# A copy out of PSUM in softmax attention, moved from VectorE to ScalarE

**Trace summary.** How to read it: one execution, slowest core, us unless ns; L and a number is a source line. 1 busy time by engine, 2 the same in 40 slices (tenths; PEclk the granted TensorE clock), 3 DMA queues, 4 the chain that set the end, 5 groups by cost and what they waited for, 6 DMA issues and landing times.

```text
span 676.0 us, 13979 instructions
## 1 busy us (share of the span) xinstructions
PE 565.4 (84%) x3882; PEld 357.2 (53%) x3883; DVE 421.6 (62%) x1244; ACT 296.0 (44%) x777; POOL 371.4 (55%) x568
## 2 busy tenths in 40 slices
PE   4678689999989989988769999898678978599990
PEld 3334234544444543445468887344435666398880
DVE  5678857778778788866635552665357666355543
ACT  2688424453545336334325553324324335165550
POOL 5777557777558867874425556032224466445560
PEclk9889799999989999989979999998979578899995
DMA  8999400000000000000112222200000001122226
GB/s 285 385 378 378 161 1 2 1 1 1 1 1 9 10 13 9 12 17 21 33 52 80 77 78 81 83 1 2 1 1 1 21 29 44 51 77 74 77 63 194
DMA packets 40357, 47.43 MB, mean 70 GB/s; under 512 B 4464, under 2 KB 27632, under 8 KB 40048
## 3 DMA queue, kind: packets, MB, share of 16 engines
q1 hardware_dynamic: 35696, 37.30, 17.0%
q0 software_dynamic: 4608, 9.48, 4.1%
HBM read 16.16 MB, written 30.60 MB: 69 GB/s over the span
## 4 chain that ended last, share of the span: by engine, by line
PE 49%; DVE 25%; issue 8%; POOL 5%; DVEq 5%; DMA 3%; ACT 3%; POOLq 1%; SPq 1%; ACTq 0%
PE bank L1298 13%; PE bank L1306 5%; PE bank L826 5%; PE bank L838 4%; PE bank L1664 3%; POOL slot_rows L464 3%; DVE first_two L998 2%; DVE o L985 2%; DVE ot L990 2%; PE bank L1290 2%; DVE o L981 2%; PE bank L848 2%; PE bank L814 2%; PE bank L1106 2%; PE bank L1677 2%
## 5 line engine op out<-in xcount | busy, mean ns | idle before, releaser
L910 ACT ACTIVATE probs<-bank 128x512 f32<-128x512 f32 (+1 forms) x192 | 88.6, 524 | 106.5 <-PE bank L814 106.4
L1219 POOL DMA_INDIRECT results<-big,homes x80 | 76.4, 955 | 76.8 <-ACT big L1361 76.2
L950 POOL TENSOR_SCALAR_AFFINE_SELECT probs<-probs 128x128 f32<-128x128 f32 (+1 forms) x192 | 69.7, 379 | 52.4 <-ACT probs L910 50.4
L1298 PE MATMUL bank<-big,probs 128*128 128x128 f32 x640 | 94.5, 293 | 1.4
L826 PE MATMUL bank<-probs,big 128*64 128x256 f32 (+3 forms) x512 | 91.6, 459 | 0.0
L1298 PEld LDWEIGHTS bank<-big,probs 128*128 128x128 f32 x640 | 81.7, 200 | 10.3 <-issue 5.3
L957 POOL TENSOR_TENSOR first_two<-probs 128x384 f32<-128x384 f32 x64 | 63.0, 1004 | 6.3 <-issue 6.3
L1353 ACT ACTIVATE big<-bank 128x256 f32<-128x256 f32 x80 | 30.7, 383 | 68.7 <-PE bank L1298 68.2
L1380 DVE COPY homes<-big 128x1 int32 (+1 forms) x80 | 12.3, 154 | 68.9 <-PE bank L1290 68.9
L1595 POOL TENSOR_SCALAR_AFFINE_SELECT big<-big 128x512 f32<-128x512 f32 x32 | 20.0, 648 | 60.3 <-ACT big L1783 60.2
L1306 PE MATMUL bank<-wfo,big 128*128 x320 | 48.7, 276 | 0.4 <-DVE big L1386 0.4
(11 more groups left out here) (240 smaller groups left out, 1138.7 us busy)
## 6 DMA issues: line engine op xcount, KB each, us to landing
slot_rows<-blank SPq DMA_DIRECT2D x2, 9804.0 KB, 52.1
big<-slot_rows SPq DMA_DIRECT2D x80, 64.5 KB
qks<-results SPq DMA_DIRECT2D x16, 256.0 KB, 4.6
wff<-in_ffn_in SPq DMA_DIRECT2D x1, 2304.0 KB, 12.4
results<-big,homes POOLq DMA_INDIRECT x80
wfo<-in_ffn_out SPq DMA_DIRECT2D x1, 1152.0 KB, 13.2
x<-in_x_in SPq DMA_DIRECT2D x4, 256.0 KB, 3.3
out<-x SPq DMA_DIRECT2D x4, 256.0 KB, 2.7
```

The costliest lines, as they stand in the source:

```text
L910: se.activation(probs[:, 2 * p + i, 512 * c:512 * c + WIDTH[c]], SB[(2 * c + i) % 3][:, 0:WIDTH[c]], ACT.Exp).then_inc(S["expd"], 1)
L950: last = ge.affine_select(out=blk, in_=blk, compare_op=ALU.is_ge, fill=0.0, base=0, pattern=[[0, n], [1, P]] if n > 1 else [[1, P]], chann ...
L1219: nc.gpsimd.indirect_dma_start(yg[f][:, :], bass.IndirectOffsetOnAxis(homes[:, j:j + 1], 0), ys[:, j % NB, :], None).then_inc(stored_y[j % ...
L1298: last = te.matmul(MID[k][:, c * P:(c + 1) * P], wst[:, k, c * P:(c + 1) * P], xT[:, k, :], start=True, stop=True)
```

**Starting point.**

- time, median of 3 runs: 674.61 us (672.21 to 677.08)
- the profiled execution: time, span: 677.8 us, 676.0 us
- busy: PE, DVE, ACT, POOL: 84%, 62%, 44%, 55% of the span
- granted TensorE clock, mean: 0.93 of full speed
- stretch 193 to 243 us, within attention: busy PE, DVE, ACT, POOL: 45.5, 39.6, 24.4, 39.0 of 50 us
- stretch 105 to 143 us, earlier in attention: busy PE, DVE, ACT, POOL: 37.0, 27.7, 18.2, 26.9 of 38 us

**Computes.**

```python
Q = normalize(x @ W_q.T)                     # 16 heads of 4
K = normalize(x @ W_k.T)
V = x @ W_v.T                                # 16 heads of 64
Qn = normalize(einsum('bthd,hde->bthe', Q, W_nudge))
scores = einsum('bqhd,bkhd->bhqk', Qn, K) * SCALE + k_bonus   # k_bonus: a term of each key
scores = where(causal, -inf, scores)
attn = softmax(scores)
out = einsum('bhqk,bkhv->bqhv', attn, V) @ W_out.T
x = x + out
```

**Change tried.** The function `operands`, which copies bank 6 to `qkt`, goes from VectorE's program to ScalarE's. On VectorE it stood behind the sums of the step's first pair and ahead of its first normalisation; on ScalarE it stands behind the last exponentials of the step. It is an activation with the function Copy in place of a tensor_copy, on the same data and with the same waits. The first copy, ahead of step 0, moves too.

```diff
@@ attn_act (ScalarE) @@
             act.sem_inc(S["expd"], 3)
 
+            def operands(s):
+                act.wait_ge(S["turned"], s + 1)
+                if s > 0:
+                    act.wait_ge(S["scored"], 12 * s)
+                se.activation(qkt[:, :, :].rearrange("p k t -> p (k t)"), TB, ACT.Copy).then_inc(S["operands"], 1)
+
+            operands(0)
+
             def exps(s, p, c):
...
                     exps(s, p, 2)
+                    if p == 1 and s < STEPS - 1:
+                        operands(s + 1)
                     if at == 3 and b > 0 and p == 0:
                         route_scored_act(act, 0, b - 1, TURN_A)
@@ attn_dve (VectorE) @@
-            def operands(s, first=False):
-                dve.wait_ge(S["turned"], s + 1)
-                if not first:
-                    dve.wait_ge(S["scored"], 12 * s)
-                ve.tensor_copy(qkt[:, :, :].rearrange("p k t -> p (k t)"), TB).then_inc(S["operands"], 1)
-
             def step(s):
                 b, g = s // NG, s % NG
                 sums(s, 0)
                 sums(s, 1)
-                if s < STEPS - 1:
-                    operands(s + 1)
                 norm(s, 0, s == 0)
...
-            operands(0, True)
             for s in range(STEPS):
                 step(s)
```

**Effect.** Slower: a run takes 1.2% more time than it did.

The first comparison timed each kernel four times: 681.43 us (679.56 to 687.62) for the changed kernel, 675.85 us (672.21 to 682.96) for the one before; ratio 1.0116, 95% interval 1.0068 to 1.0163. The forecast was 674.8 us (671.0 to 678.5), within 1%.

The account below looks back on a forecast made before the run. Attention was taken as set by TensorE and a ring: VectorE's sums release TensorE's denominators, which release VectorE's normalisation. Terms 0, 0 and +0.3 us on 674.6 gave 674.9; the forecast was 674.8 us, range 671.0 to 678.5.

Parts of the forecast that it names:

- the base: Starting time of the sum: 674.6 us for the kernel before, whose three times spread from 672.2 to 677.1.
- VectorE's copy lies in the shadow of the denominators: Attention steps: copy over at 202.23, normalisation waits for denominators until 202.81; removing 15 x 0.68 us gains 0.
- ScalarE's copy takes about 1,020 ns and is ready in time: Attention steps: copy estimated from the exponentials' times, ends near 202.80, TensorE first reads it at 203.79; cost 0.
- The spare time: In the attention step shown, 1.0 us between the end of ScalarE's copy and TensorE's first read of it.
- The first copy adds 0.34 us once: Ahead of step 0: one weight load of the scores waits for this copy, 1.02 - 0.68 = 0.34 us longer.
- GpSimd might speed up without VectorE's copies beside it: Strongest way to faster: GpSimd's adds and masks give back a third of 10 us, 671 us; over 1% faster: 0.04.
- Within 1%: Whole kernel: time changes by no more than 1% either way, given a chance of 0.91.
- The sum 674.6 + 0.3 us: Whole kernel: time before plus the first copy's extra, 674.9 us, with 0 for the later copies on both engines.

**Why the prediction was wrong, and where it was right.**

**The main cause of the measured outcome** is that the forecast stood on three low executions of the kernel before. Their median was 674.6 us. Executed 80 more times, in four later calls on four chips, the same kernel took 671.38 to 687.23 us, mean 678.4, standard deviation 3.9. The changed kernel's 681.43 us was no odd draw: 12 more executions had a mean of 680.9. So of the 681.43 - 674.8 = 6.6 us by which the forecast was missed, 678.4 - 674.6 = 3.8 us are the base, and only about 2 us are the change.

With that scatter the means of four executions of each kernel differ by 3.9 x sqrt(1/4 + 1/4) = 2.8 us by chance alone. The first comparison's means differed by 682.5 - 676.7 = 5.8 us, give or take 2.9 by their own scatter. Timed again, 12 executions beside 23, the changed kernel was 1.65 ± 1.16 us slower (0.24%; ratio 1.0036, interval 0.9997 to 1.0076). Both together, weighted by their uncertainty, make 2.2 ± 1.1 us, about 0.3%.

**What makes the scatter.** An execution's time goes with TensorE's mean granted clock. Of before's 80 executions, the 26 at 0.935 or more of full speed took 674.7 us in the mean, the 38 between took 679.0, and the 16 at 0.928 or less took 682.8. In the traces the clock is at its lower level, 1.2 GHz instead of 2.4, behind waits of TensorE: in the profiled execution after the change it idled 1.48 us for VectorE, and the next eight projection matmuls took 2.05 us where at full clock they took 1.14. The Trainium skill says the same of the two levels (TensorE: Matmul & The Clock Gate, "What's actually happening"): the array is throttled unless it has been busy. This trace agrees. That the clock alone makes the scatter isn't shown: long waits make both a late end and a low clock, and a run meant to part them (filling TensorE's waits with idle matmuls) filled too much, was 15 us longer, and settled nothing.

**What makes such waits** is how VectorE and GpSimd meet. A VectorE tensor_tensor of 128x32 took 0.19 us when it began just before GpSimd's adds and 0.88 us when it began behind, and TensorE waited for it. A tensor_reduce beside the same adds kept its 0.18 us. The Trainium skill states this rule (SBUF — State Buffer, "Who interferes with whom"): a VectorE instruction with two inputs in SBUF contends with a GpSimd instruction that reads SBUF. The trace agrees. The margin can be hundredths of a microsecond: 195.11 against 195.12 in the profiled execution before, though the changed kernel's first such instruction began 0.48 us behind the adds. Moving the copy is neither needed for a long wait nor sure to bring one. The kernel before with a like copy added on ScalarE, VectorE's copy in place, waited 1.85 us, and the changed kernel with a 0.70 us transposition in the copy's place had no wait there, a clock of 1.00 from 193 to 243 us, and the shortest span, 672.2 us. But the two go together: at the two places where TensorE waits for VectorE's count of routed rows, it waited 1.48 us or more in 7 of 8 cases where VectorE's time was left free (four profiled executions), and in 2 of 8 where it was taken. A step with such a wait was 0.9 to 2.3 us longer than the same step without. And chance decides too: of two executions of the changed kernel, one waited 1.55 us at the second place and one not at all.

Point by point:

- *VectorE's copy lies in the shadow of the denominators, so taking it off is worth 0: right that nothing is gained, but the 0 was probably too low.* The copies took 10.9 us, VectorE's busy time fell by only 6.2, and nothing was gained. Even with no later copies on either engine the kernel was no faster (3.06 ± 1.08 us over before). The prediction put no price on VectorE's later instructions falling in with GpSimd's in another way; the kernels with the later copies off VectorE were 2.1 ± 0.6 us slower, taken together.
- *ScalarE's copy takes about 1,020 ns and is ready in time: right.* It took 1,032 ns, ended at 205.86 us in the step looked at, and was read at 206.40. The spare time was 0.5 us, not 1.0, but in 16 steps only the first copy held up a matmul, by 0.2 us. A like copy, from SBUF, added on ScalarE to the kernel before changed the mean by -0.93 ± 1.49 us.
- *The first copy adds 0.34 us once: right in kind.* From the start of the turns to the first scores it went from 94.37 - 92.90 = 1.47 us to, in the second profile of the change, 95.05 - 93.31 = 1.74 us: 0.27 us. The first copy moved alone measured +0.95 ± 0.95 us.
- *GpSimd might speed up without VectorE's copies beside it, the way to a faster kernel: it did not.* Its adds took 1,004 ns before and 1,002 after, its masks 379 and 376.
- *Within 1%: not what the first comparison showed (1.0116), but what the longer one did (1.0036).*
- **The step that failed** was the base and the range: "671.0 to 678.5, as the three times of before already spread from 672.2 to 677.1". Three times are no measure of this kernel. Its mean is 678.4 us, and executions to 687.2 us occur. The sum 674.6 + 0.3 us was 3.8 us low in its first term and, by the kernels taken together, some 2 us low in its second. A forecast of "no change" had to be about 678.5 us, with medians of a few executions some 4 us to either side, and that range would have held 681.43. The three times could not give that mean; that 674.6 is uncertain by some us they could, as they lie 4.9 us apart.

**What stays open** is how surely the rest of about 0.3% belongs to the change, and by what. The four kernels whose later copies are off VectorE (the change, the later copies alone moved, no later copies, VectorE's time refilled) had means 1.4 to 3.1 us over before in the longer comparisons. Each beside before of its own call and weighted by their uncertainty, with the first comparison they make 2.1 ± 0.6 us, and without it 1.9 ± 0.7. The refilled kernel left out, it is 2.2 ± 0.7. The two kernels that keep the later copies there had +0.95 and -0.93 us, together 0.4 ± 0.8. So a small cost of freeing VectorE is likely. The errors take executions as independent, which may flatter them: in one call the first 13 of before's 23 executions had a mean of 677.0 us and the last 10 682.1. An estimate from the traces comes close: 7/8 - 2/8 of two places, at a mean of 1.45 us for a step with the long wait, make 1.8 us. But eight profiled executions, two of them of one kernel, don't prove it. Refilling VectorE's time with a transposition should have taken it back; at +1.69 ± 1.42 us that is neither confirmed nor excluded.

**What to carry to other kernels.**

Work that ends inside another engine's shadow gains nothing when removed, however busy its engine looks: read what ends the next wait. Before a forecast of "no change" gets a range, ask how far executions of the same kernel differ; three times 5 us apart mean that the next median may lie as far outside. When a first comparison shows 1% and no row in the trace belongs to the change, time both kernels again before explaining it. Look for the same pattern in a kernel that lacks the change, and count it over all traces: one that has it shows that it can come without the change, not that the change leaves it as frequent.

**What the runs showed that I had not expected.**

- One kernel and one input took 671.4 to 687.2 us, and 12 to 15 us of that within one call on one chip. Part of what differs between executions: two VectorE instructions of 0.19 us do or do not fall behind GpSimd's 1 us adds (then 0.57 to 1.02 us), and TensorE's wait for them is followed by matmuls at half clock (2.05 us for 1.14). How much of the 16 us that makes isn't shown.
- Taking fifteen copies off both engines left the kernel 0.45% slower than before (682.26 us beside 679.21, 3.06 ± 1.08 us), with less work in it.
- Filling TensorE's waits held its clock at 1.00 through attention and still cost 15 us: at 0.93 us each, the fills were longer than the waits that they were meant for.
